# Attention: denominators turned by 32x32 blocks on VectorE, and no work beyond the last image

### What is the reference?

```python
q, k, v = split_heads(h @ wq.T), split_heads(h @ wk.T), split_heads(h @ wv.T)
q, k = q * cos + rotate_half(q) * sin, k * cos + rotate_half(k) * sin
scores = einsum('bhtd,bhsd->bhts', q, repeat(k, 2)) / sqrt(16)
att = softmax(where(causal, scores, -1e30), axis=-1)
y = einsum('bhts,bhsd->bhtd', att, repeat(v, 2))
x = x + y.transpose(0, 2, 1, 3).reshape(B, T, 64) @ wo.T
```

### What does the change do?

A chunk's factors are now found on VectorE alone: `unnormed` is transposed in blocks of 32x32, so that queries lie on partitions and each head's denominators in every 32nd column; these at most twelve columns are inverted and multiplied in, and the result is transposed back. The product with the constant matrix is gone. The chunk ends and the turns have fixed places in the list (`END_OF_CHUNK`, `TURN_AT`; before, the output of a chunk came two steps after its factors, now one). Steps that belong to an image past the last are left out on every engine, with the loads and the final waits for them; several loads are issued at other points of the queue's program.

```diff
+END_OF_CHUNK = {4: [("norm", 0)], 5: [("output", 0)], 10: [("norm", 1)], 11: [("output", 1)]}
+TURN_AT = {3: 0, 6: 1, 7: 2, 8: 3, 12: 4}
...
-    return order + [("values", x) for x in after[N_SETS]] + [("gather", 2)] + turns_left + [
-        ("denominators", 2), ("project_v", 0), ("norm", 2), ("output", 2)]
+    return order + [("values", x) for x in after[N_SETS]] + [
+        ("gather", 2), ("turn", 5), ("norm", 2), ("project_v", 0), ("output", 2)]
...
+def owner(image, kind, x):
+    return image + {"max": 1, "shift": 1, "shift_rows": 1, "project_v": 2, "turn": 3}.get(kind, 0)
+def image_steps(image, images):
+    return [(kind, x) for kind, x in ORDER if 0 <= owner(image, kind, x) < images]
...
@@ sync: in the turn of an image @@
-                    sp.wait_ge(shared_read, START + now.times(len(SHARED), PROLOGUE_SHARED))
-                    load_z(soon)
-                    load_hn(last)
-                    copy_biased(soon)
-                    sp.wait_ge(max_scores, START + soon.times(N_MAX))
-                    sp.wait_ge(biased_loaded[later.slot], START + later.of_slot(16))
-                    lay_out_split(later)
-                    place_shift(soon, use(now, ("shift_rows", 0)))
+                    if last.number < images:
+                        sp.wait_ge(v_ready, START + now.times(1, 2))
+                        sp.wait_ge(shared_read, START + use(soon, "turn", 5))
+                        load_hn(last)
+                    if soon.number < images:
+                        sp.wait_ge(scores, START + now.times(2 * N_SETS))
+                        copy_biased(soon)
+                    if soon.number < images:
+                        load_z(soon)
+                    if later.number < images:
+                        lay_out_split(later)
+                    if soon.number < images:
+                        place_shift(soon, use(soon, "shift_rows", 0))
...
@@ gpsimd @@
-                    split_up(later, now.times(len(SHARED), PROLOGUE_SHARED))
+                    if later.number < images:
+                        split_up(later, use(later, "turn", 5))
...
@@ scalar, gather @@
-                            act.wait_ge(y_ready, START + now.times(3, x))
+                            act.wait_ge(turned, START + now.times(3, x))
...
@@ vector @@
+            def normalize_chunk(m, c):
+                n, w = m.times(3, c), -(-(Q_CHUNKS[c][1] - Q_CHUNKS[c][0]) // 32) * 32
+                cells = by_query[:, 0:w].rearrange("p (b r) -> p b r", r=32)
+                ratio = den_recip[:, 0:w // 32]
+                dve.wait_ge(unnormed_ready, START + n + 1)
+                dve.transpose(by_query[:, 0:w], unnormed[:, 0:w]).then_inc(turned, 1)
+                dve.wait_ge(turned, START + n + 1)
+                dve.reciprocal(ratio, by_query[:, HD:w:32]).then_inc(inverted, 1)
+                dve.wait_ge(inverted, START + n + 1)
+                dve.tensor_tensor(cells, cells, ratio.unsqueeze(2).to_broadcast([P, w // 32, 32]), ALU.mult)\
+                   .then_inc(scaled, 1)
+                dve.wait_ge(scaled, START + n + 1)
+                if n > 0:
+                    dve.wait_ge(shared_ready, START + use_output(n - 1))
+                dve.transpose(y[:, 0:w], by_query[:, 0:w]).then_inc(y_ready, 1)
...
-                        elif kind == "denominators":
...
-                            dve.reciprocal(recip[:, 0:w // 2], shared[:, 0:w // 2]).then_inc(recip_ready, 1)
...
-                            dve.reciprocal(recip[:, w // 2:w], shared[:, w // 2:w]).then_inc(shared_read, 1)
...
-                            dve.tensor_tensor(y[:, 0:w], unnormed[:, 0:w], recip[:, 0:w], ALU.mult)\
-                               .then_inc(y_ready, 1)
...
@@ tensor @@
-                        elif kind == "denominators":
-                            w = Q_CHUNKS[x][1] - Q_CHUNKS[x][0]
-                            pe.wait_ge(unnormed_ready, START + now.times(3, x + 1))
-                            pe.wait_ge(shared_read, START + at - 1)
-                            pe.matmul(shared[:, 0:w], chip.const(C_DEN), unnormed[:, 0:w], start=True, stop=True)\
-                              .then_inc(shared_ready, 1)
```

More of the change, by code:

```diff
@@ L926, in value_turns @@
     return turns
+END_OF_CHUNK = {4: [("norm", 0)], 5: [("output", 0)], 10: [("norm", 1)], 11: [("output", 1)]}
+TURN_AT = {3: 0, 6: 1, 7: 2, 8: 3, 12: 4}
 def attention_order():
-    order, maxima, later, turns = [], 0, [], 0
+    order, maxima = [], 0
     after = value_turns()
     for t in range(N_SETS):
-        step = later.pop(0) if later else []
-        order += [x for x in step if x[0] != "norm"] + [("scores", t)]
+        ends = END_OF_CHUNK.get(t, ())
+        order += [x for x in ends if x[0] == "output"] + [("scores", t)]
         until = min(N_MAX, -(-N_MAX * (t + 1) // (N_SETS - 2)))
@@ L939, in attention_order @@
             if x in LAST_SET:
-                c = LAST_SET.index(x)
-                order.append(("gather", c))
-                later = [[("denominators", c), ("norm", c)], [], [("output", c)]]
+                order.append(("gather", LAST_SET.index(x)))
         items = [("max", q) for q in range(maxima, until)]
         order += items[:1]
[L945 to L948, removed]
+        order += [x for x in ends if x[0] != "output"]
+        if t in TURN_AT:
+            order.append(("turn", TURN_AT[t]))
         order += items[1:]
@@ L954, in attention_order, with shared_uses @@
         maxima = until
-    for x in later:
-        order += x
-    turns_left = [("turn", c) for c in range(turns, 6)]
-    return order + [("values", x) for x in after[N_SETS]] + [("gather", 2)] + turns_left + [
-        ("denominators", 2), ("project_v", 0), ("norm", 2), ("output", 2)]
+    return order + [("values", x) for x in after[N_SETS]] + [
+        ("gather", 2), ("turn", 5), ("norm", 2), ("project_v", 0), ("output", 2)]
 ORDER = attention_order()
-SHARED_KINDS = ("turn", "shift_rows", "denominators", "output")
-SHARED = [x for x in ORDER if x[0] in SHARED_KINDS]
+SHARED_KINDS = ("turn", "shift_rows", "output")
 PROLOGUE_SHARED = 3 * 6 + 1
+def owner(image, kind, x):
+    return image + {"max": 1, "shift": 1, "shift_rows": 1, "project_v": 2, "turn": 3}.get(kind, 0)
+def image_steps(image, images):
+    return [(kind, x) for kind, x in ORDER if 0 <= owner(image, kind, x) < images]
+def shared_uses(images):
+    uses, n = {(m, "turn", c): 6 * m + c + 1 for m in range(3) for c in range(6)}, PROLOGUE_SHARED
+    uses[0, "shift_rows", 0] = PROLOGUE_SHARED
+    for m in range(images):
+        for kind, x in image_steps(m, images):
+            if kind in SHARED_KINDS:
+                n += 1
+                uses[owner(m, kind, x), kind, x] = n
+    return uses
 class Image:
@@ L1024, in attend @@
         shift_row = sb("shift_row", P, BF16)
-        unnormed, recip, y = sb("unnormed", 384), sb("recip", 384), sb("y", 384)
+        unnormed, by_query, y = sb("unnormed", 384), sb("by_query", 384), sb("y", 384)
+        den_recip = sb("den_recip", 384 // 32)
         x2 = sb("x2", TP)
@@ L1051, in attend @@
         unnormed_ready = sem("unnormed_ready")
-        recip_ready = sem("recip_ready")
+        turned, inverted, scaled = sem("turned"), sem("inverted"), sem("scaled")
         y_ready = sem("y_ready")
@@ L1055, in attend, with use, use_output @@
         NSPLIT, NSHIFT, SHIFT_DMAS, N_CLEARED = 5, 5, 2 * 16, 11
-        def use(image, step):
-            return image.number * len(SHARED) + (PROLOGUE_SHARED + SHARED.index(step) + 1)
+        uses = shared_uses(images)
+        def use(image, kind, x):
+            return uses[image.number, kind, x]
+        def use_output(n):
+            return uses[n // 3, "output", n % 3]
         start_counts(nc, counts)
@@ L1066, in turn_images @@
         def turn_images(i, k):
-            return Image(i, k), Image(i, k + 1), Image(i, k + 2), Image(i, k + 3)
+            return [Image(*divmod(2 * i + k + n, 2)) for n in range(4)]
         @block.sync
@@ L1079, in lay_out_split @@
             def lay_out_split(m):
+                if m.number > 1:
+                    sp.wait_ge(max_scores, START + m.times(N_MAX) - N_MAX)
+                    sp.wait_ge(biased_loaded[m.slot], START + m.of_slot(16))
                 sp.wait_ge(split_steps, START + m.times(NSPLIT, NSPLIT))
@@ L1116, in place_shift, with store_x2 @@
                   .then_inc(shift_placed[m.slot], 16)
+            def store_x2(m):
+                sp.wait_ge(shared_read, START + use(m, "output", 2))
+                sp.dma_start(bass.AP(dram["x2"].tensor, m.times(D * TP), [[TP, D], [1, TP]]), x2[0:D, :])\
+                  .then_inc(x2_stored, 16)
+                i, k = divmod(m.number, 2)
+                sp.dma_start(bass.AP(dram["x2"].tensor, (images + k) * D * TP + i, [[TP, D], [1, 1]]),
+                             x2[0:D, L:T], allow_slow_non_contiguous=True).then_inc(x2_stored, 16)
             sp.wait_ge(cleared, START + N_CLEARED)
@@ L1132, in _ @@
```

(73 more changed lines are left out.)

### What did one profiled run look like?

The page is one execution under the profiler, slowest core; times in us unless marked ns, Lnnn a source line. Parts: engine busy times, 40 slices in busy tenths (PEclk is TensorE's granted clock), DMA queues, the critical chain, the costliest instruction groups (busy, mean ns, idle before and its releaser), DMA issues. The chain is left out here.

```text
span 3800.7 us, 50188 instructions
## 1 busy us (share of the span) xinstructions
PE 3140.5 (83%) x18724; PEld 1407.5 (37%) x18724; DVE 2517.8 (66%) x3970; ACT 1752.6 (46%) x2747; POOL 672.3 (18%) x404
## 2 busy tenths in 40 slices
PE   6873337888888888888888886999999999999998
PEld 2321113444444444444444442333333333333333
DVE  3884434777767776777777675666666666666666
ACT  4653540444434444434444343555555555555554
POOL 0000003122221222211222211122222122122221
PEclk8986665999999999999999997999999999999999
DMA  3216754344433444333444333000001000000110
GB/s 116 87 61 170 188 144 86 54 80 81 80 63 62 79 81 78 71 65 70 80 81 81 68 58 68 23 23 23 23 23 28 26 23 23 23 23 23 29 31 12
DMA packets 87741, 238.30 MB, mean 63 GB/s; under 512 B 24704, under 2 KB 24704, under 8 KB 84204
## 3 DMA queue, kind: packets, MB, share of 16 engines
q1 hardware_dynamic: 87212, 233.66, 27.9%
q10 hardware_dynamic: 288, 1.44, 0.1%
HBM read 105.25 MB, written 81.87 MB: 49 GB/s over the span
## 5 line engine op out<-in xcount | busy, mean ns | idle before, releaser
L1270 DVE TENSOR_REDUCE a_maxima<-psum 128x1 f32<-128x512 f32 (+4 forms) x1353 | 822.6, 643 | 312.0 <-PE psum L1382 160.7
L1226 ACT ACTIVATE a_probs<-psum 128x516 f32<-128x516 f32 (+5 forms) x1152 | 628.1, 596 | 816.9 <-PE psum L1405 426.1
L1720 ACT ACTIVATE e_gate<-psum,unscale 128x512 f32<-128x512 f32 (+2 forms) x712 | 486.2, 686 | 602.3 <-PE psum L1962 592.5
L1962 PE MATMUL psum<-e_halves,w 128*128 128x512 f16 (+2 forms) x2846 | 726.7, 381 | 19.0 <-ACT e_gate L1720 19.0
L1855 DVE SCALAR_TENSOR_TENSOR e_hidden<-psum,unscale,e_gate 128x512 f32<-128x512 f32 (+2 forms) x711 | 528.1, 745 | 258.9 <-PE psum L1962 192.4
L1378 PE MATMUL psum<-a_split 96*128 96x512 bf16 (+3 forms) x1584 | 471.7, 341 | 104.4 <-DVE a_maxima L1270 92.8
L1962 PEld LDWEIGHTS psum<-e_halves,w 128*128 128x128 f16 (+2 forms) x2846 | 287.2, 107 | 501.9 <-issue 216.9
L1405 PE MATMUL psum<-a_biased 99*128 99x258 bf16 (+5 forms) x2304 | 418.2, 279 | 24.4 <-ACT a_probs L1226 17.6
L1972 PE MATMUL psum<-e_hidden,late 128*64 128x512 f32 (+1 forms) x1048 | 344.8, 629 | 62.9 <-DVE e_hidden L1855 62.5
L1177 POOL TENSOR_TENSOR a_qk<-a_by_cos,a_by_sin 96x1026 f32<-96x1026 f32 x34 | 80.2, 2358 | 1340.7 <-DVE a_x L1332 1284.5
L1423 PE MATMUL psum<-a_probs,a_values 128*32 128x258 f32 (+4 forms) x4608 | 311.3, 387 | 0.0
(11 more groups left out here) (231 smaller groups left out, 3832.6 us busy)
## 6 DMA issues: line engine op xcount, KB each, us to landing
a_biased<-a_split SPq DMA_DIRECT2D x33, 1154.2 KB, 9.6
a_split<-scratch_parts SPq DMA_DIRECT2D x204, 128.2 KB, 4.7
scratch_parts<-a_parts SPq DMA_DIRECT2D x34, 577.1 KB, 3.6
a_split<-scratch_parts SPq DMA_DIRECT2D x204, 64.1 KB, 5.0
a_hn<-scratch_hn SPq DMA_DIRECT2D x35, 256.5 KB, 5.9
e_x<-scratch_x SPq DMA_DIRECT2D x17, 513.0 KB, 4.3
e_h<-scratch_h SPq DMA_DIRECT2D x17, 513.0 KB, 5.1
a_z<-scratch_z SPq DMA_DIRECT2D x33, 256.5 KB, 4.7
```

The source lines that it names most:

```text
L1226: act.activation(pr[(2 * x + half) % RING][0:keys, :, 0:n], psum[0:keys, b:b + 2, 0:n], ACT.Exp, scale=HD ** -0.5)\
L1270: dve.tensor_reduce(to, got, AX_X, ALU.max).then_inc(max_taken, 1)
L1720: act.activation(gate[y % GATE_RING][0:held, :], bank[A_BANKS[y % 2]][0:held, :], ACT.Silu, scale=chip.unscale[0:held, 0:1]).then_inc(gate ...
L1962: ins = pe.matmul(to[0:held, :], weights[:, at:at + held], cut(halves[slot][b], c), start=part == 0, stop=part == 1)
```

### How fast was the old version?

| what | before |
|---|---|
| median of 3 runs | 3803.92 us (3802.94 to 3818.59) |
| the profiled execution, its time | 3802.52 us |
| its span | 3800.7 us, 50188 instructions |
| TensorE matmul busy over the span | 3140.5 us (83%) |
| VectorE busy | 2517.8 us (66%) |
| ScalarE busy | 1752.6 us (46%) |
| GpSimd busy | 672.3 us (18%) |
| mean granted TensorE clock | 0.935 of full speed |

### What was expected?

TensorE's queue with its waits, mostly for VectorE's maxima, was taken to set attention's 52 us per image. Savings of 131 us in attention plus 18 and 9 at the end, 158 us, gave 3646 us, range 3605 to 3700.

### Did it help?

The edit cost 2.0% of the run time.

The changed kernel takes 3884.24 us (median, 3879.65 to 3887.40); the kernel before, run beside it, 3806.93 us. The ratio is 1.0197, with a 95% interval of 1.0171 to 1.0223: 2% slower.

What follows compares the result with a forecast made beforehand.

Steps and rivals of the forecast that it cites:

- since it comes a step after its factors: TensorE's output in attention: would wait for y less, coming a step after its factors; no separate size given.
- the 4.1 us that the forecast gained per image: Attention: removed product, idle time before it and shorter TensorE waits together, about 4.1 us per image.
- the removed product and the idle time before it: TensorE in attention: products spreading the denominators, 2.5 us per image, and idle time before them, 1.4 us, go.
- the full clock of the kernel before: Attention: TensorE works 44.6 us of each 52 us at the full clock; no clock change was priced.
- The four new VectorE instructions: VectorE's factors: two transpositions, a twelve-column reciprocal and a product, 2.0 us against 2.9, so 3 us less per image.
- Waits for the maxima: TensorE waiting for VectorE's maxima in attention, 2.8 us per image: some of these waits get shorter.
- The saving at the end: Last images: 18 us from image 31's dropped maxima for an absent image, about 9 us from projections for absent images.
- the forecast's sum of 158: Whole kernel: 131 us in attention plus 18 and 9 us at the end, 158 us saved.
- the forecast had 131: Attention: about 4.1 us per image over 32 images, 131 us saved.
- The strongest way to the other side: VectorE transpositions at 1.2 us per 192 columns: VectorE becomes the bound, about 3840 us; slower given 0.03.

### Why was the prediction wrong?

The forecast was 3646 us, faster by 4%; measured was 3884 us, slower by 2%.

**The step that failed** is the sentence that the output would wait for y less, "since it comes a step after its factors". Before, it came two steps after them. The diff moved it closer, and of its two steps one was what hid VectorE's work. Of the 4.1 us that the forecast gained per image, 2.5 + 1.4 = 3.9 were the removed product and the idle time before it, which leaves 0.2 for shorter waits, those for y among them. Measured, TensorE idles 5.7 us per image in front of the outputs, against 10.3 us over 21.7 images, 0.5 us, in the kernel before: 5.2 us lost. That is the main cause of the outcome, and it is shown: with the outputs of the first two chunks moved back to two steps behind their factors, and nothing else changed, the time falls by 182 us, 4.8% of the kernel before, to 3681.66 us where the kernel before takes 3795.61.

**The clock was not in the sum at all.** The forecast took the full clock of the kernel before as given. In attention it fell from 0.97 to 0.90: TensorE idled 1.6 to 2.2 us three times per image and behind most of these waits ran at 1.2 GHz for a while, with a pair of output products taking 1.54 us instead of 0.86. Products that nobody reads, put into these waits, brought the clock to 1.00 and made the kernel 3.2% (123 us) faster. With both placements mended, the outputs moved back and GpSimd's splitting started after the third output, the kernel is 226 us faster than the changed one; about half of that is put down to the clock, an estimate from these 123 us and from TensorE's busy time. The Trainium skill, TensorE: Matmul & The Clock Gate, section "HAM oscillation — how this bites in real kernels", describes a kernel whose recurring waits, of 3 to 5 us for DMA, let the clock fall again in every round. This trace shows the same kind of loss with shorter waits, three of 1.6 to 2.2 us per image at a mean clock of 0.90, and not behind every one.

**GpSimd against VectorE was missed.** The diff moves the start of GpSimd's splitting from behind the third output to right behind the sixth turn; the forecast doesn't name it and has no term for it. GpSimd's first addition of 2.35 us then runs beside the third chunk's product, which takes 2.07 us instead of 0.46. With the splitting started after the third output, all 96 products take at most 0.56 us and the time falls by 52 us, 1.4% of the kernel before. The Trainium skill, SBUF — State Buffer, section "Who interferes with whom", states that a VectorE instruction with two SBUF inputs contends with a GpSimd instruction that reads SBUF, that the shared ports are locked exclusively and the order of issue decides who blocks, and that a VectorE instruction with at most one SBUF input, outside the two-port modes, does not contend. This trace agrees: the product, issued after the addition, ends 0.3 us after it, and the transposition (0.47) and the reciprocal (0.22) are not held up.

**What held.** The four new VectorE instructions were estimated at 2.0 us against 2.9; undisturbed they take 0.53 + 0.22 + 0.52 + 0.55 = 1.8 us. The removed product and its idle time, 3.9 us per image, are gone. Waits for the maxima became shorter, by 1.3 us per image in the changed kernel and by 0.8 with both placements mended. The saving at the end was put at 18 + 9 = 27 us for the last images, the 9 us without a row for them. It is there but its size was not isolated by a run: from the copy of the last image's first chunk to the last write of attention's result the traces show 45.7 us before, 33.6 after, and 27.3 with both placements mended. With both mended the kernel takes 3637.38 us, 158 us less than the kernel before on the same chip, which is the forecast's sum of 158. That the two agree to the microsecond is luck: in the middle of attention an image takes 47.7 us instead of 52.1, which is about 141 us over 32 images where the forecast had 131, so less than its 27 us came from the end. In size, though, the forecast priced the change as if its schedule were neutral, and the schedule cost 226 us: 5.95% of 3795.61, the difference of the two ratios to the kernel before, 1.0197 and 0.9602.

**The strongest way to the other side** was named as slow transpositions. They took 0.53 to 0.55 us for up to 384 columns; that mechanism did not occur.

### What carries over to other kernels?

When a step between two engines gets shorter, count how many steps of other work stand between producer and consumer before and after: taking away 1.1 us of VectorE's work per chunk did not help here, since the distance that hid the rest went from two steps to one. Price each new gap on a busy TensorE twice, as idle time and as matmuls at half speed behind it; filling a gap with products whose result is thrown away tells the two apart. When a release moves earlier on one engine, look at what then runs beside it, GpSimd beside VectorE instructions with two SBUF inputs above all.

### What did the runs show of the hardware?

- At or behind 60 of 72 idle gaps of 1.6 to 2.2 us (three in each of 24 images of 55.5 us), TensorE ran at 1.2 GHz for a while: 0.90 granted in attention, against 0.97 before and 1.00 with the gaps filled.
- A VectorE product of two SBUF operands over 288 columns took 2.07 us beside a GpSimd addition of 2.35 us, and 0.46 us without it. A transposition and a reciprocal of one SBUF operand beside the same addition were not longer. GpSimd's next addition took 2.57 us instead of 2.36.
- A transposition of 128x384 float32 in 32x32 blocks on VectorE takes 0.56 us, as long as a product over the same columns. A reciprocal of 12 columns takes 0.23 us from SBUF, where one of 192 from PSUM took 1.34 us.
